# A causal mask added by VectorE in the score banks, and a split output product in a differential attention

## The edit

In the second layer the mask is no longer put into the score banks by two matmuls with the identity. The score matmuls start the banks themselves, and VectorE adds the mask in place, ahead of the maxima; the copy of the second half of pT now stands between the additions and the maxima. In the differential layer the attention output and the output weights are split, and the output product is done with three fp32r matmuls for each fp32 one. The buffers of p that lay where the halves now lie have moved.

```diff
@@ weight_plan, l1a
-            "wo": Weights(heads(b[:, 8192:12288])),
+            "wo": Weights(heads(b[:, 8192:12288]), heads(ra(6144, 10240)), heads(rb(8192, 12288))),
@@ split_high
-        if not diff:
-            nc.scalar.activation(W["wo"].hi[...], W["wo"].raw[...], ACT.Copy)
+        nc.scalar.activation(W["wo"].hi[...], W["wo"].raw[...], ACT.Copy)
@@ split_low
-        if not diff:
-            nc.vector.tensor_tensor(W["wo"].lo[...], W["wo"].raw[...], W["wo"].hi[...].bitcast(F32), ALU.subtract)
+        nc.vector.tensor_tensor(W["wo"].lo[...], W["wo"].raw[...], W["wo"].hi[...].bitcast(F32), ALU.subtract)
@@ TensorE, score
-                        nc.tensor.matmul(PSs[a][:, :], ident_b[:, :], mask[:, :], start=True, stop=False, skip_group_check=True)
+                        if diff:
+                            nc.tensor.matmul(PSs[a][:, :], ident_b[:, :], mask[:, :], start=True, stop=False, skip_group_check=True)
...
-                                                  B.kT[lo:hi, h % 2, k * P:(k + 1) * P], start=False, stop=(b == 3),
+                                                  B.kT[lo:hi, h % 2, k * P:(k + 1) * P], start=not diff, stop=(not diff or b == 3),
@@ TensorE, output
-                    if diff:
-                        for b in range(4):
-                            mm = nc.tensor.matmul(PY[:, 0:D], B.oT32[:, h % 2, b * P:(b + 1) * P], W["wo"].raw[:, h * 4 + b, :], ...)
-                    else:
-                        mm = product(nc, PY[:, 0:D], [...])
+                    mm = product(nc, PY[:, 0:D], [(parts(lambda t: t[:, h % 2, b * P:(b + 1) * P], B.oT),
+                                                   both(lambda t: t[:, h * 4 + b, :], W["wo"])) for b in range(4)],
+                                 first=(h == 0), last=(h == N - 1), skip_group_check=True)
@@ ScalarE, copy_oT
-                if diff:
-                    nc.scalar.activation(B.oT32[:, (g - j) % 2, :], PO[:, :], ACT.Copy).then_inc(oT_ready.sem, 1)
-                else:
-                    nc.scalar.activation(B.oT[0][:, (g - j) % 2, :], PO[:, :], ACT.Copy).then_inc(oT_high.sem, 1)
+                nc.scalar.activation(B.oT[0][:, (g - j) % 2, :], PO[:, :], ACT.Copy).then_inc(oT_high.sem, 1)
@@ VectorE
+            def low_oT(s, g, j):
+                dve.wait_ge(*oT_high(s - j + 1))
+                c = (g - j) % 2
+                nc.vector.tensor_tensor(B.oT[1][:, c, :], PO[:, :], B.oT[0][:, c, :].bitcast(F32),
+                                        ALU.subtract).then_inc(oT_ready.sem, 1)
+
+            def add_mask(s):
+                for a in range(2):
+                    dve.wait_ge(*scored(2 * (s - 2) + 1 + a))
+                    nc.vector.tensor_tensor(by_head(PSs[a][:, :]), by_head(PSs[a][:, :]),
+                                            mask[:, 0:P].unsqueeze(1).broadcast_to([P, 4, P]), ALU.add).then_inc(masked.sem, 1)
...
-                    dve.wait_ge(*scored(2 * (s - 2) + 1 + a))
+                    dve.wait_ge(*(scored if diff else masked)(2 * (s - 2) + 1 + a))
@@ VectorE, step
-                if on(2):
-                    maxima(s)
+                if not diff and on(2):
+                    add_mask(s)
                 if not diff and on(4):
                     dve.wait_ge(*p_turned(2 * (s - 4) + 2))
                     nc.vector.tensor_copy(B.pT[:, 1, :], PPT[:, :]).then_inc(pT_ready.sem, 1)
+                if on(2):
+                    maxima(s)
...
                     if on(4):
                         renormalise(s, g)
+                    if on(5):
+                        low_oT(s, g, 5)
```

More of the change, by code:

```diff
@@ L1033, in rope_attention @@
      attended, y_done, qT_ready, kT_ready, v_ready, _, _, _, div_ready, _, _, _, _,
-     q_roped, k_roped, q_read, k_read, _, nmax, exped, sums_inv, p_ready, pT_ready, oT_ready, y_read,
+     q_roped, k_roped, q_read, k_read, masked, nmax, exped, sums_inv, p_ready, pT_ready, oT_ready, y_read,
      res_ready, ln_mean, ln_sq, ln_var, ln_rstd, x_sq, x_ms, x_rs, u_ready, relued, coef, coef2) = chip.S
@@ L1049, in rope_attention @@
     parts = lambda f, pair: (f(pair[0]), f(pair[1]))
-    late = B.p_late.rearrange("p (b n) -> p b n", b=2)
+    by_head = lambda t: t.rearrange("p (b k) -> p b k", b=4)
+    late = [B.v[:, :, 3 * P:4 * P], by_head(B.ctx4[:, :])]
     def p_buf(h, a):
-        if not diff:
[L1055 to L1058, removed]
+        if not diff or a == 1 or h < 2:
+            return by_head(B.p[:, h % 2, a, :])
+        return late[h - 2]
     def groups(eng, body):
@@ L1075, in split_high @@
         nc.scalar.activation(W["wq"].hi[:, :, g * GW:(g + 1) * GW], W["wq"].raw[:, :, g * GW:(g + 1) * GW], ACT.Copy, scale=L.scale)
-        if not diff:
-            nc.scalar.activation(W["wo"].hi[:, 4 * g:4 * g + 4, :], W["wo"].raw[:, 4 * g:4 * g + 4, :], ACT.Copy)
+        nc.scalar.activation(W["wo"].hi[:, 4 * g:4 * g + 4, :], W["wo"].raw[:, 4 * g:4 * g + 4, :], ACT.Copy)
         nc.scalar.activation(W["wkv"].hi[:, g, :, :], W["wkv"].raw[:, g, :, :], ACT.Copy).then_inc(w_high.sem, 1)
@@ L1084, in split_low @@
                                        in1=W["wq"].hi[:, :, c].bitcast(F32), op0=ALU.mult, op1=ALU.subtract)
-        if not diff:
-            nc.vector.tensor_tensor(W["wo"].lo[:, 4 * g:4 * g + 4, :], W["wo"].raw[:, 4 * g:4 * g + 4, :],
-                                    W["wo"].hi[:, 4 * g:4 * g + 4, :].bitcast(F32), ALU.subtract)
+        nc.vector.tensor_tensor(W["wo"].lo[:, 4 * g:4 * g + 4, :], W["wo"].raw[:, 4 * g:4 * g + 4, :],
+                                W["wo"].hi[:, 4 * g:4 * g + 4, :].bitcast(F32), ALU.subtract)
         nc.vector.tensor_tensor(W["wkv"].lo[:, g, :, :], W["wkv"].raw[:, g, :, :], W["wkv"].hi[:, g, :, :].bitcast(F32),
@@ L1147, in turn_p @@
                     for b in range(4):
-                        mm = nc.tensor.transpose(PPT[:, b * P:(b + 1) * P], p_buf(h, a)[:, b * P:(b + 1) * P], ident[:, :])
+                        mm = nc.tensor.transpose(PPT[:, b * P:(b + 1) * P], p_buf(h, a)[:, b, :], ident[:, :])
                     mm.then_inc(p_turned.sem, 1)
@@ L1170, in output @@
                         pe.wait_ge(*y_read(i))
-                    if diff:
-                        for b in range(4):
-                            mm = nc.tensor.matmul(PY[:, 0:D], B.oT32[:, h % 2, b * P:(b + 1) * P], W["wo"].raw[:, h * 4 + b, :],
-                                                  start=(h == 0 and b == 0), stop=(h == N - 1 and b == 3), skip_group_check=True)
-                    else:
-                        mm = product(nc, PY[:, 0:D], [(parts(lambda t: t[:, h % 2, b * P:(b + 1) * P], B.oT),
-                                                       both(lambda t: t[:, h * 4 + b, :], W["wo"])) for b in range(4)],
-                                     first=(h == 0), last=(h == N - 1), skip_group_check=True)
+                    mm = product(nc, PY[:, 0:D], [(parts(lambda t: t[:, h % 2, b * P:(b + 1) * P], B.oT),
+                                                   both(lambda t: t[:, h * 4 + b, :], W["wo"])) for b in range(4)],
+                                 first=(h == 0), last=(h == N - 1), skip_group_check=True)
                     if h == N - 1:
@@ L1270, in exponentials @@
                         j = a * 4 + b
-                        e = nc.scalar.activation(p_buf(h, a)[:, b * P:(b + 1) * P], PSs[a][:, b * P:(b + 1) * P],
+                        e = nc.scalar.activation(p_buf(h, a)[:, b, :], PSs[a][:, b * P:(b + 1) * P],
                                                  ACT.Exp, bias=B.nm[:, j:j + 1], accum_out=B.sums[:, h, j:j + 1])
@@ L1280, in relu @@
                 for b in range(4):
-                    c = slice(b * P, (b + 1) * P)
-                    r = nc.scalar.activation(p_buf(h, 0)[:, c], p_buf(h, 1)[:, c], ACT.Relu, accum_out=B.dsum[:, b:b + 1])
+                    r = nc.scalar.activation(p_buf(h, 0)[:, b, :], p_buf(h, 1)[:, b, :], ACT.Relu, accum_out=B.dsum[:, b:b + 1])
                 r.then_inc(relued.sem, 1)
@@ L1459, in difference @@
                 for b in range(4):
-                    c = slice(b * P, (b + 1) * P)
-                    m = nc.vector.scalar_tensor_tensor(out=p_buf(h, 1)[:, c], in0=p_buf(h, 1)[:, c], scalar=B.c2[:, b:b + 1],
-                                                       in1=p_buf(h, 0)[:, c], op0=ALU.mult, op1=ALU.add)
+                    m = nc.vector.scalar_tensor_tensor(out=p_buf(h, 1)[:, b, :], in0=p_buf(h, 1)[:, b, :], scalar=B.c2[:, b:b + 1],
+                                                       in1=p_buf(h, 0)[:, b, :], op0=ALU.mult, op1=ALU.add)
                 m.then_inc(u_ready.sem, 1)
@@ L1472, in renormalise @@
                 dve.wait_ge(*div_ready(2 * (s - 4) + 2))
-                pn = p_buf(h, 0).rearrange("p (b k) -> p b k", b=4)
+                pn = p_buf(h, 0)
                 nc.vector.tensor_tensor(pn, pn, B.rs[:, 4:8].unsqueeze(2).broadcast_to([P, 4, P]),
@@ L1506, in step @@
                     if on(4):
```

(13 more changed lines are left out.)

## The program it belongs to

```python
# second attention layer (L0 ffn): 32 heads of 64, 8 key/value heads, causal
h = _rms(x, ln_w)
q, k = _rope((h @ wq)..., (h @ wk)...)
scores = einsum('bqhd,bkhd->bhqk', q, k) / sqrt(64)
scores = where(causal, scores, -1e30)
attn = softmax(scores)
x = x + (attn @ v) @ wo

# differential attention layer (L1 attn): 16 heads of 2 x 64, window 64
s1, s2 = q1 @ k1.T / 8, q2 @ k2.T / 8          # both masked with `allowed`
diff = relu(softmax(s1) - lam * softmax(s2))
diff = diff / (sum(diff) + 1e-6)
out = (diff @ v) @ Wo
```

## The kernel as it stood

| what | before |
|---|---|
| time, median of 3 (us) | 2787.84 (2787.48 to 2791.93) |
| the profiled execution: time / span (us) | 2787.38 / 2785.6 |
| second layer, 980 to 1050 us: PE / DVE / ACT busy (us of 70) | 70.00 / 52.02 / 46.56 |
| differential layer, 1960 to 2030 us: PE / DVE / ACT busy (us of 70) | 70.00 / 55.93 / 57.85 |
| granted TensorE clock in both stretches | 1.00 |
| masks by matmul, second layer (L1111) | two of 128x512 bf16 a group, 0.60 us busy |
| output product, second layer (L146, split) | 12 matmuls 128x256, 1.67 us busy |
| output product, differential layer (L1173, fp32) | 8 records 128x256, 1.89 us busy |

### One profiled run, no edit

One profiled execution on the slowest core, in us unless ns is written; L12 is line 12 of the kernel. 1 busy time (PEld: TensorE's weight loads), 2 busy tenths in 40 slices (PEclk: granted clock), 3 DMA queues, 4 the chain that ended last, 5 costly groups with the idle time before them and its releaser, 6 DMA issues. The chain is left out here.

```text
span 2785.6 us, 56025 instructions
## 1 busy us (share of the span) xinstructions
PE 2327.6 (84%) x17626; PEld 2001.8 (72%) x17626; DVE 1847.3 (66%) x5088; ACT 1645.5 (59%) x5872; POOL 876.3 (31%) x1072
## 2 busy tenths in 40 slices
PE   2221499999979999999659994899999989999966
PEld 1010499999967888888439994688888879999844
DVE  3876466666667777777587774777777735555543
ACT  3221377777756666666417773788888845555521
POOL 0533333333322222222325553454455200000010
PEclk9555699999989999999859997999999999999988
DMA  5101300000000000000137774111111010000000
GB/s 217 38 21 56 111 5 4 6 4 6 4 1 1 0 0 0 0 0 0 70 119 260 251 246 133 18 18 18 17 17 17 2 39 6 6 6 6 2 0 30
DMA packets 64762, 122.04 MB, mean 44 GB/s; under 512 B 11085, under 2 KB 51312, under 8 KB 62520
## 3 DMA queue, kind: packets, MB, share of 16 engines
q0 software_dynamic: 23568, 63.85, 8.5%
q1 hardware_dynamic: 41128, 57.40, 5.9%
HBM read 99.65 MB, written 24.18 MB: 44 GB/s over the span
## 5 line engine op out<-in xcount | busy, mean ns | idle before, releaser
L1271 ACT ACTIVATE p<-bank,nm 128x128 f32<-128x128 f32 x896 | 317.6, 383 | 68.1 <-DVE nm L1437 68.1
L1589 POOL TENSOR_TENSOR work<-work 128x512 f32<-128x512 f32 x128 | 162.5, 1269 | 542.0 <-DVE work L1423 542.0
L476 PE MATMUL bank<-work,weights_a 128*128 128x128 f32 x2048 | 252.6, 277 | 1.2 <-ACT qko L610 0.7
L476 PEld LDWEIGHTS bank<-work,weights_a 128*128 128x128 f32 x2048 | 247.3, 194 | 7.6 <-ACT qko L610 0.9
L146 PE MATMUL bank<-weights_b_r,qko_r 128*128 128x256 f32 x1536 | 214.5, 289 | 0.0
L1437 DVE TENSOR_REDUCE nm<-bank 128x4 f32<-128x512 f32 x256 | 164.8, 685 | 62.5 <-PE bank L1118 62.5
L1271 ACT ACTIVATION_READ_ACCUMULATOR p<-bank,nm 128x1 f32 x896 | 198.9, 222 | 0.0
L146 PE MATMUL bank<-weights_b_r,xT_hi 128*128 128x256 f32 (+1 forms) x640 | 192.1, 337 | 0.9 <-ACT qko L1260 0.9
L146 PEld LDWEIGHTS bank<-weights_b_r,qko_r 128*128 128x128 f32 x1536 | 191.6, 190 | 0.5 <-DVE qko_r L740 0.4
L146 PE MATMUL bank<-weights_a_r,xT_hi 128*128 128x512 f32 (+1 forms) x384 | 154.6, 403 | 10.7 <-ACT qko L1260 4.6
L1118 PEld LDWEIGHTS bank<-qko 64*128 64x128 f32 x2048 | 124.3, 187 | 52.1 <-issue 50.8
(11 more groups left out here) (431 smaller groups left out, 6765.6 us busy)
## 6 DMA issues: line engine op xcount, KB each, us to landing
moe_out<-work SPq DMA_DIRECT2D x47, 256.0 KB, 2.9
weights_b<-l0a_wg_in SPq DMA_DIRECT2D x1, 2304.0 KB, 10.3
X<-x_in SPq DMA_DIRECT2D x1, 2048.0 KB, 17.5
weights_a<-l0x_wq_in SPq DMA_DIRECT2D x1, 2048.0 KB, 12.1
weights_a<-l0x_wo_in SPq DMA_DIRECT2D x2, 1024.0 KB, 19.0
work<-ctxT_in SPq DMA_DIRECT2D x32, 64.0 KB, 1.8
work<-ctx_in SPq DMA_DIRECT2D x32, 64.0 KB, 1.7
weights_b<-l0f_wq_in SPq DMA_DIRECT2D x1, 2048.0 KB, 8.7
```

The costliest lines, as they stand in the source:

```text
L476: mm = nc.tensor.matmul(PQ[:, b * P:(b + 1) * P], W["wq"].whole[:, t, c], B.xT32[:, t * P:(t + 1) * P], start=(t == 0), stop=(t == KT - 1))
L1271: e = nc.scalar.activation(p_buf(h, a)[:, b * P:(b + 1) * P], PSs[a][:, b * P:(b + 1) * P], ACT.Exp, bias=B.nm[:, j:j + 1], accum_out=B.su ...
L1589: nc.gpsimd.tensor_tensor(B.qr[:, :], B.t1[:, :], B.t2[:, :], ALU.add).then_inc(q_roped.sem, 1)
```

## On the chip

Change in run time: +1.5%.

The kernel takes 2829.64 us (median of 4, 2825.69 to 2834.22) against 2788.42 us before: 1.0147 times, 95% interval 1.0135 to 1.0159. It is slower, by 41 us.

The account below looks back on a forecast made before the run. The prediction took a VectorE loop to bound the second layer and TensorE the differential one. 2788 + 42 - 18 + 4 = 2816 us, put at 2814 for growth partly absorbed by idle ends; range 2794 to 2834.

Parts of the forecast that it names:

- a loop through VectorE, not TensorE's load, sets the second layer after the change: Second layer: the two additions lengthen the loop maxima, division, turned p, projection, rope; period from 8.0 to about 8.65 us.
- 0.6 us of slack: Second layer's VectorE loop before the change: about 0.2 us ahead of p's turn and 0.4 ahead of the maxima.
- Its size, 42 us: Second layer: additions cost 1.25 to 1.35 us in the loop; 0.65 us more a group over 64 groups.
- taking the masks off TensorE gives nothing in this loop: Second layer: removing mask matmuls (0.53 us) doesn't shorten the VectorE loop.
- the path named: Second layer: the rope waits for the projection, and the projection for the turned p.
- The strongest rival: VectorE adds in idle time, TensorE stays the limit; 34 and 18 us come off, near 2740 us; faster: chance 0.12.
- the split output product saves 18 us: Differential layer: output product takes 1.44 us instead of 1.73, saving 0.28 us a group over 64 groups.
- TensorE always busy: Differential layer: TensorE is always busy, with a group of 7.7 us.
- the new subtraction fits into VectorE's wait: Differential layer: the 0.69 us subtraction mostly fits into VectorE's 0.72 us wait for the projection.
- splitting the output weights costs 4 us: Differential layer, first tile: splitting adds four times 1.34 us on VectorE, some 4 us in all.

## Afterwards

### Why the prediction was right in the whole and wrong in one layer

The forecast was 2814 us (2794 to 2834), slower; measured were 2829.64, inside the range and 16 us above the point. The trace grew by 39.3 us where the terms summed to 28. One term was 8 us too dear and another gave nothing of its 18 us; that these errors partly cancel is luck. The main cause of the outcome is the two additions of the mask in the second layer, 1.20 us a group ahead of the softmax division that TensorE then waits for. With the masks put back on TensorE alone the kernel took 2791.5 us, 38 us less than with the whole change.

**That a loop through VectorE, not TensorE's load, sets the second layer after the change: right.** The forecast followed maxima, division, the turn of p, the projection and the rope, with 0.6 us of slack, and put both additions into it. After the change the loop takes 8.40 us a group against 8.0, TensorE waits 0.90 us for the divided p, and the layer is 34.0 us longer. That place and not load is the reason was shown by two additions of the same size and duration behind the division, with the masks on TensorE: 2791.1 us with them and 2791.5 without, though VectorE was then busy for 61.7 us of 70, more than with the real ones (58.1).

**Its size, 42 us: too high by 8.** The forecast took 0.65 us a group. Three groups of a tile grew by about 0.4 and the first of each tile by 0.9, 0.53 in the mean (a tile went from 32.4 to 34.5 us). Each part of the loop was some hundredths shorter than assumed: the additions 1.20 and not 1.25 to 1.35, the signal to TensorE 0.04 and not 0.1, the rope 1.73 and not 1.81. The slack of 0.6 us was read in one group and does not hold for the first group of a tile: there TensorE already waited for the divided p before the change.

```profile
1014.60 0.42 PEld L1148 LDWEIGHTS bank<-ident,p 128*128 128x128 f32 x4 [0.22 <-DVE p L1446]
```

In that group the loop also holds the low half of the turned x on VectorE (0.52 us, ahead of the division), and TensorE turns the next x ahead of the scores, so that the additions wait 0.34 us for them. With the 8.40 us of the others this gives 9.26; it took 9.2.

**That taking the masks off TensorE gives nothing in this loop: right for the path named, but there is a second path of the same length.** After the change the scores start at 1012.27 us and end just as the rope does; both release the additions at 1013.48. By that, two masks of 0.53 us ahead of the scores would be felt there. This is read from the trace; masks and additions together were not run. What the masks are worth alone was run: without any mask the kernel took 2762.7 us, 25 us less than before. The strongest rival, VectorE doing the additions in its idle time for 2740 us in all, had a true part (TensorE's time is worth something) and failed on the place of the work.

**That the split output product saves 18 us: this step failed.** The forecast read "TensorE always busy" in the differential layer as "whatever TensorE saves comes off the time", and priced the product at 0.28 us a group less. The price was right, though made up otherwise: TensorE's order became 0.29 us shorter in a group, 0.21 in the product and 0.08 in its earlier start. But the layer gained nothing, 30.13 us a tile against 30.15 (three groups of 7.5 us and a first one of 7.7, the length that the forecast took for all). The second half of the projection waits for ScalarE's copy of the turned k, which stands behind eight exponentials and was due at the very moment at which the matmul had started before. With that copy moved between the two batches of exponentials the whole kernel took 2816.7 us, 13 us less than with the change as it is, and the layer 14.8 us less from first to last rope product. With the same move in the kernel before it took 2786.4 against 2787.2 us, no difference. With the copy early in both, a tile takes 29.12 us with the change and 30.23 without, 0.28 a group: the saving is the one forecast, and all of it was waited away. The trace of before had a sign of it, at the weight load of that matmul:

```profile
2002.01 0.19 PEld L146 LDWEIGHTS bank<-weights_a_r,xT_hi 128*128 128x128 f32 x1 [0.21 <-issue]
```

The wait is unnamed, and the load starts 0.40 us behind the one before it, where its neighbours follow at 0.23; with the copy moved it follows at 0.22. So the signal only just arrived, before TensorE had become any faster.

**That the new subtraction fits into VectorE's wait: right.** The wait of 0.72 us ahead of the rope is gone and the time did not grow by it. **That splitting the output weights costs 4 us: right.** With the masks on TensorE and all the rest of the change the kernel took 2791.5 us, 1.0012 (1.0003 to 1.0022) times before, and the differential layer 3.4 us more from first to last rope product. The start of the layer accounts for it: from the first rope product to the eighth are 59.35 us after the change and 55.61 before, and three of the four new subtractions on the weights, 1.41 to 1.47 us each, lie there. No run took the splitting alone away.

The Trainium skill, in "Perfetto Trace Analysis", section "Identifying the Most-Contended Engine", says that the busy share of matmuls is no good measure of how close TensorE is to its limit, as matmuls are pipelined. This case agrees: TensorE read 70.00 of 70 us in both layers before, and yet it waited 0.22 us once a tile for the divided p in the second layer. The same section has the engine with the highest occupancy optimised first. Here the busy share was no guide to the cost of added work: with VectorE at 61.7 of 70 us it cost nothing, and at 58.1 it cost 34 us.

### What to carry to other kernels

In a software pipeline over several engines, write down the loops (who releases whom, back to the same instruction of the next group) with the slack of each, and put new work where its engine waits, not where the data happens to be ready. Work taken off the busiest engine pays only down to the next loop: look for every signal that arrives just as it is needed, the unnamed "issue" gaps too, before counting the saving. If a wait must be traded for a split or a moved operation, test whether one copy ahead in another engine's order gives the saving back; here that was 13 us.

### What the runs showed of the hardware

- An addition in place in a score bank, fp32 128x512 with a bf16 mask broadcast over four heads, takes as long on VectorE as one from SBUF to SBUF: two at 1.29 us together, the next instruction 1.20 us after the first one's start, against 0.68 each at 0.60 us apart. The Trainium skill, in "VectorE: DVE Perf Modes", section "The perf-mode tier table", lists `tensor_tensor` at the plain rate for fp32 in SBUF and for any operand in PSUM; the trace agrees.
- Three fp32r matmuls for each fp32 one were not dearer. Twelve of 128x128 by 256 columns took 1.52 us in TensorE's order at the full granted clock, four in fp32 (8 records) 1.73. The first of them also started sooner behind the attention product, by 0.08 us (0.91 against 0.99).
- Two additions more a group on VectorE, at 61.7 us busy of 70, left the layer's time as it was: 518.2 us against 517.9 without them.
